# Edge aggregation in a graph network: one-hots made in place, TensorE's tests taken for two tiles, sums copied out by VectorE

## The edit

1. In both layers TensorE tests two tiles at once. If neither holds the end of a window, both are multiplied after one test of the bank; otherwise each goes through the old tests.
2. Layer 0: VectorE makes the one-hots of 7 tiles directly in the buffer that TensorE reads; no DMA copy.
3. Layer 1: ScalarE makes them there as relu(w - w * |column - target|), two instructions per tile.
4. Layer 1: VectorE copies a closed window's sums out of PSUM and makes the one-hot of the next window's first tile. The root is a shifted-integer guess with three Newton steps on VectorE. Loads of x and stores of the normalised rows go from ScalarE's queue to SyncE's.

```diff
@@ aggregate (layer 0)
-                @block.sync
-                def _(sp):
-                    ...
-                            sp.wait_ge(batch_mm, i * 2 + j)
-                            sp.dma_start(onehot[:, j * BATCH:(j + 1) * BATCH, :], hots(i)[:, j * BATCH:(j + 1) * BATCH, :]
-                                         ).then_inc(hot_in[j], 16)
...
+                    def hots(i, j):
+
+                        first = i * UN + j * BATCH
+                        if i > 0:
+                            dve.wait_ge(batch_mm, i * 2 + j)
+                        V.tensor_tensor(onehot[:, j * BATCH:(j + 1) * BATCH, :], near.to_broadcast([P, BATCH, WIN]),
+                                        dst_rel[:, first:first + BATCH].unsqueeze(2).to_broadcast([P, BATCH, WIN]),
+                                        ALU.is_equal).then_inc(hot_ready, 1)
...
                     for i in range(TURNS):
-                        if 0 < i < TURNS - 1:
-                            made(i + 1)
-                        if i < TURNS - 1:
-                            weights(i + 1)
-                        messages(i)
+                        for j in range(2):
+                            if i > 0:
+                                hots(i, j)
+                            if j == 1 and i < TURNS - 1:
+                                weights(i + 1)
+                            messages(i, j)
...
                     with pe.Fori(0, TURNS) as i:
                         ...
-                        for k in range(UN):
-                            ...
+                        for k in range(0, UN, 2):
+                            with pe.If((bits & (3 << k)) > 0):
+                                single(i, k, bits)
+                                single(i, k + 1, bits)
                             with pe.Else():
+                                bank = pe.snap(bank_reg, min_val=0, max_val=1)
+                                with pe.If(bank > 0):
+                                    added(i, k, i * UN + k, 1)
+                                    added(i, k + 1, i * UN + (k + 1), 1)
+                                with pe.Else():
+                                    added(i, k, i * UN + k, 0)
+                                    added(i, k + 1, i * UN + (k + 1), 0)
@@ aggregate_rows (layer 1; TensorE's loop changes in the same way)
                 @block.vector
...
+                        for w in range(WPB):
+                            q = b * WPB + w
+                            dve.wait_ge(closed, q + 1)
+                            for c in range(WPB):
+                                n = CHUNK + ZC if c == WPB - 1 else CHUNK
+                                ins = V.tensor_copy(r[w * WIN:(w + 1) * WIN, c * CHUNK:c * CHUNK + n],
+                                                    acc[c * WIN:(c + 1) * WIN, q % 2, 0:n])
+                            ins.then_inc(flushed, 1)
+                            next_hot(q + 3)
...
+                        v = s[:, 1:2]
+                        st.step(V.tensor_scalar_add(v, v, LN_EPS))
+                        st.step(V.tensor_scalar(guess, v.bitcast(i32), 1, None, ALU.logical_shift_right))
+                        st.step(V.tensor_scalar(guess, guess, -1, GUESS, ALU.mult, ALU.add))
+                        y = guess.bitcast(f32)
+                        for _ in range(3):
+                            st.step(V.scalar_tensor_tensor(part, y, v, y, ALU.mult, ALU.mult))
+                            st.step(V.tensor_scalar(part, part, -0.5, 1.5, ALU.mult, ALU.add))
+                            st.step(V.tensor_tensor(y, y, part, ALU.mult))
+                        V.tensor_tensor(v, v, y, ALU.mult)
+                        V.tensor_scalar(halves(x), row_ps, s[:, 0:1], y, ALU.subtract, ALU.mult).then_inc(norm_ready, 1)
...
                 @block.scalar
                 def _(act):
+                    for i in range(TURNS):
+                        for j in range(2):
+                            n, first = i * 2 + j, i * UN + j * BATCH
+                            if n > 0:
+                                act.wait_ge(hot_ready, n)
+                            for k in range(BATCH):
+                                ins = nc.scalar.activation(gaps[j][:, k, :], iota_f[:, 0:WIN], ACT.Abs,
+                                                           bias=neg_dst[:, first + k:first + k + 1])
+                            ins.then_inc(apart, 1)
+                            act.wait_ge(apart, n + 1)
+                            if i > 0:
+                                act.wait_ge(batch_mm, n)
+                            for k in range(BATCH):
+                                ins = nc.scalar.activation(onehot[:, j * BATCH + k, :], gaps[j][:, k, :], ACT.Relu,
+                                                           bias=ex[:, first + k:first + k + 1],
+                                                           scale=neg_ex[:, first + k:first + k + 1])
+                            ins.then_inc(hot_ready, 1)
```

More of the change, by code:

```diff
@@ L17 @@
 WIN_BITS = 6
-BIG_TURNS = 21
+GUESS = 0x5f3759df
 NW = NP // WIN
@@ L173, in gnn_ffn @@
                     + [wgf[:, NW * WIN:NW * WIN + ROW]])
[L174 to L179, removed]
         sg = tmp[0].rearrange("p (a n) -> p a n", a=AHEAD)
@@ L1363, in aggregate @@
             row_in = [sem(f"row_in{k}" + L) for k in range(RING)]
-            hot_in = [sem(f"hot_in{j}" + L) for j in range(2)]
-            msg_ready, hot_made, open_ready, tile_mm, open_mm, table_ready = (
-                sem(n + L) for n in ("msg", "hot_made", "open_hot", "tile_mm", "open_mm", "open_table"))
+            msg_ready, hot_ready, open_ready, tile_mm, open_mm, table_ready = (
+                sem(n + L) for n in ("msg", "hot_ready", "open_hot", "tile_mm", "open_mm", "open_table"))
             closed, flushed, zero_set, batch_mm, ex_set = (
@@ L1415, in weights, with messages @@
                         V.tensor_copy(ex_ps[i % 2], ex[:, i * UN:(i + 1) * UN, :]).then_inc(ex_set, 1)
-                    def messages(i):
-                        dve.wait_ge(ex_set, i + 2)
-                        for k in range(UN):
+                    def messages(i, j):
+                        if j == 0:
+                            dve.wait_ge(ex_set, i + 2)
+                        for k in range(j * BATCH, (j + 1) * BATCH):
                             dve.wait_ge(row_in[k], i * 16 + 16)
@@ L1426, in _ @@
                     dve.wait_ge(ex_set, 1)
-                    made(0)
+                    hots(0, 0)
+                    hots(0, 1)
                     weights(0)
@@ L1476, in _, with single @@
                     pe.reg_mov(bank_reg, 0)
+                    def single(i, k, bits):
+                        t = i * UN + k
+                        bank = pe.snap(bank_reg, min_val=0, max_val=1)
+                        with pe.If(bank > 0):
+                            added(i, k, t, 1)
+                        with pe.Else():
+                            added(i, k, t, 0)
+                        with pe.If((bits & (1 << k)) > 0):
+                            close()
+                            pe.load(regs, bend[0:1, ds(t, 2)])
+                            b0, b1 = [pe.snap(r, min_val=j, max_val=NW - 2 + j) for j, r in enumerate(regs)]
+                            with pe.Fori(b0 + 1, b1 + 1) as b:
+                                pe.reg_mov(bank_reg, b & 1)
+                                bank = pe.snap(bank_reg, min_val=0, max_val=1)
+                                with pe.If(bank > 0):
+                                    opened(b, k, t, 1)
+                                with pe.Else():
+                                    opened(b, k, t, 0)
+                                with pe.If(b1 > b):
+                                    close()
                     with pe.Fori(0, TURNS) as i:
@@ L1480, in _ @@
                         bits = pe.snap(bits_reg[0], min_val=0, max_val=(1 << UN) - 1)
[L1481 to L1485, removed]
-                            with pe.Else():
[L1487 to L1500, removed]
+                        for k in range(0, UN, 2):
+                            with pe.If((bits & (3 << k)) > 0):
+                                single(i, k, bits)
+                                single(i, k + 1, bits)
+                            with pe.Else():
+                                bank = pe.snap(bank_reg, min_val=0, max_val=1)
+                                with pe.If(bank > 0):
+                                    added(i, k, i * UN + k, 1)
+                                    added(i, k + 1, i * UN + (k + 1), 1)
+                                with pe.Else():
+                                    added(i, k, i * UN + k, 0)
+                                    added(i, k + 1, i * UN + (k + 1), 0)
                     close()
@@ L1537, in aggregate_rows @@
             row_in = [sem(f"row_in{k}" + L) for k in range(RING)]
[L1538 to L1544, removed]
```

(107 more changed lines are left out.)

57 lines of the change are left out of this document (2 added, 55 removed).

## What the kernel has to compute

```python
def gat_layer(x, W, a_src, a_dst, bias, src, dst, heads, out_c, concat):
    ...
    ex = jnp.exp(e - m[dst])
    z = jax.ops.segment_sum(ex, dst, num_segments=n)
    alpha = ex / (z[dst] + 1e-16)
    msg = h[src] * alpha[:, :, None]
    out = jax.ops.segment_sum(msg, dst, num_segments=n)
    ...
h = gat_layer(x, W1, ..., heads=8, out_c=96, concat=True)    # layer 0
h = jax.nn.elu(h)
out = gat_layer(h, W2, ..., heads=1, out_c=768, concat=False)  # layer 1
...
x = x + gnn(layernorm(x))      # and then layernorm(x) for the experts
```

## The kernel as it stood

| | |
|---|---|
| time, median of 3 runs | 2723.61 us (2719.73 to 2727.58) |
| profiled execution, its own time | 2723.45 us |
| its span | 2721.7 us |
| TensorE matmuls busy | 1941.9 us (71%) |
| VectorE busy | 1301.7 us (48%) |
| ScalarE busy | 531.6 us (20%) |
| GpSimd busy | 1160.4 us (43%) |
| bytes moved by DMA | 595.48 MB, mean 219 GB/s |

### Its profile

One profiled execution on the slowest core, in us unless ns is written; L12 is line 12 of the kernel. 1 busy time (PEld: TensorE's weight loads), 2 busy tenths in 40 slices (PEclk: granted clock), 3 DMA queues, 4 the chain that ended last, 5 costly groups with the idle time before them and its releaser, 6 DMA issues. The chain is left out here.

```text
span 2721.7 us, 35882 instructions
## 1 busy us (share of the span) xinstructions
PE 1941.9 (71%) x9881; PEld 1078.1 (40%) x9882; DVE 1301.7 (48%) x2598; ACT 531.6 (20%) x1147; POOL 1160.4 (43%) x1248
## 2 busy tenths in 40 slices
PE   2746778967777777765578947776777686999970
PEld 1324444533333333343344512222122275777750
DVE  7626567566666666685574084222122227111216
ACT  2500001211111111143122301101011130333332
POOL 5066652056666666501411256666666400111126
PEclk9968879979999989988899979999988885999985
DMA  5322321278888888752796989999999791445559
GB/s 177 107 46 57 88 45 38 88 256 301 296 289 298 293 307 297 264 193 87 178 269 148 285 285 323 312 322 314 320 321 319 258 317 36 148 162 163 162 177 402
DMA packets 189694, 595.48 MB, mean 219 GB/s; under 512 B 40674, under 2 KB 64205, under 8 KB 189363
## 3 DMA queue, kind: packets, MB, share of 16 engines
q0 software_dynamic: 87184, 374.94, 43.4%
q1 hardware_dynamic: 80690, 160.19, 17.3%
q10 hardware_dynamic: 21744, 59.49, 5.9%
HBM read 482.20 MB, written 86.62 MB: 209 GB/s over the span
## 5 line engine op out<-in xcount | busy, mean ns | idle before, releaser
L1655 PE MATMUL acc<-ring,work 128*64 128x384 f32 x880 | 213.0, 590 | 100.2 <-issue 86.1
L1445 PE MATMUL acc<-ring,work 128*64 128x384 f32 x880 | 207.9, 558 | 86.9 <-issue 62.3
L870 PE MATMUL acc<-wg,work 128*128 128x384 f32 x600 | 233.6, 532 | 29.3 <-issue 22.5
L1384 POOL DMA_INDIRECT ring<-feat_tab,src_t x196 | 185.8, 948 | 115.7 <-PE acc L1449 58.1
L1572 POOL DMA_INDIRECT ring<-feat_tab,src_t x196 | 186.0, 949 | 109.2 <-issue 46.2
L1187 PE MATMUL acc<-wg,work 128*128 128x384 f32 x600 | 213.8, 505 | 22.3 <-ACT work L1244 21.5
L1423 DVE TENSOR_TENSOR ring<-ring,mps 128x768 f32<-128x768 f32 x196 | 183.9, 952 | 88.0 <-DMA ring<-feat_tab,src_t 65.7
L820 POOL DMA_INDIRECT edges<-score_tab,src_p x168 | 165.8, 987 | 127.5 <-PE tps L858 59.4
L1449 PEld LDWEIGHTS acc<-edges,work 128*64 128x64 f32 x882 | 128.8, 147 | 184.9 <-issue 178.0
L870 PEld LDWEIGHTS acc<-wg,work 128*128 128x128 f32 x600 | 119.6, 210 | 104.2 <-issue 43.2
L1655 PEld LDWEIGHTS acc<-ring,work 128*64 128x64 f32 x880 | 63.8, 155 | 233.3 <-issue 216.6
(11 more groups left out here) (394 smaller groups left out, 3522.6 us busy)
## 6 DMA issues: line engine op xcount, KB each, us to landing
slot_out<-ring SPq DMA_DIRECT2D x57, 384.0 KB
feat_tab<-work ACTq DMA_DIRECT2D x50, 384.0 KB
work<-big SPq DMA_DIRECT2D x84, 224.0 KB
ring<-lo_rows SPq DMA_DIRECT2D x49, 256.0 KB
ring<-mid_norm SPq DMA_DIRECT2D x29, 384.0 KB
edges<-in_w_slow SPq DMA_DIRECT2D x28, 384.0 KB
edges<-in_w_hebb POOLq DMA_DIRECT2D x28, 384.0 KB, 7.2
edges<-in_w_fast POOLq DMA_DIRECT2D x28, 384.0 KB, 9.3
```

The costliest lines, as they stand in the source:

```text
L870: m = nc.tensor.matmul(acc[:, sl * 2 + c, 0:C // 2], xT[sl][:, k, :], wg[:, k, c * (C // 2):(c + 1) * (C // 2)], start=(k == 0), stop=(k = ...
L1384: pool.indirect_dma_start(rows[k][:, 0:C], None, feat_tab[0], bass.IndirectOffsetOnAxis(ap=src_t[:, t:t + 1], axis=0)).then_inc(row_in[k], 16)
L1445: m = nc.tensor.matmul(acc[c * WIN:(c + 1) * WIN, bank, 0:CHUNK], hot, row[:, c * CHUNK:(c + 1) * CHUNK], start=start, stop=True, skip_gro ...
L1655: m = nc.tensor.matmul(acc[c * WIN:(c + 1) * WIN, bank, 0:n], hot, row[:, c * CHUNK:c * CHUNK + n], start=start, stop=True, skip_group_che ...
```

## Measured

The kernel needs nearly the same time, 0.37% less.

The kernel after takes 2713.43 us (median of 5 runs, 2711.46 to 2715.42) against 2723.61 us before. The ratio is 0.9963, with a 95% interval of 0.9948 to 0.9977: about 10 us are gained, where 72 were predicted.

What follows compares the result with a forecast made beforehand. The prediction took the gathers' DMA transfers to bound both aggregations, with TensorE's tests adding pauses. Of 44 + 41 = 85 us for one-hot copies it counted 72: 2723.6 - 72 = 2652 us, range 2605 to 2703 us.

Steps and rivals of the forecast that it cites:

- The gathers' transfers set the pace: Both aggregations, about 1.47 us per tile: transfers set the pace, TensorE's tests add pauses; one-hots off DMA give 85 us.
- GpSimd's floor will bite before all is gained: GpSimd's gather issue: 948 ns plus a gap of about 0.24 us, 1.2 us per tile, limits the gain.
- The step from 85 to 72 us: Both aggregations: because of GpSimd's own floor, only 72 of the 85 us were counted as gained.
- I give the pair test nothing of its own: TensorE's tile loop: half the tests go in about three pairs of four; no time counted beyond following the gathers more closely.
- the kernel gets faster by over 0.3%: Whole kernel: the outcome given a chance of 0.84, against 0.08 for within 0.3% and 0.08 for slower.
- the term that was to carry it: Both layers: one-hots no longer copied by DMA, 12.8 MB per layer, 44 us in the first and 41 in the second.
- What comes in should hide: New work: ScalarE's one-hots, 0.5 us of 1.4 per tile, and VectorE's some 10 us of a 22 us block, cost nothing.
- The slower ending, at 2745 us: VectorE or batch-wise one-hots hold TensorE some 1.5 us at 49 windows per layer, longer loop code cancels DMA's gain; slower: 0.08.

## Looking back

### Why the prediction was wrong

**The main cause.** The transfers don't set the pace of the two aggregations, and transfers are what the change was reckoned to give back. With as much DMA traffic as the one-hots had, 25.7 MB, put back into the changed kernel as copies that nobody waits for, it took 2715.4 us instead of 2710.7: 4.7 us, where 85 were reckoned. What makes up most of the pace is the number of the gathers. GpSimd issues a gather every 1.252 us when nothing holds it, before as after; over 392 tiles that is 490 us of a layer's 580 to 590. Two more measurements bear on it. With a quarter of the bytes in each gather the first layer went from 586.3 to 576.8 us, though the DMA engines' busy share fell from 0.84 to 0.30. With half of the gathers left out, and half of the bytes with them, the second layer went from 578.6 to 382.7 us; the bytes alone count for little there, as the copies put back lengthened it by 3.4 us. In the first layer the number of gathers was never changed: that it holds the pace there is read from the spacings. That TensorE with its stops would take nearly as long there by itself is not excluded; two rows less in the ring of row buffers cost nothing there, which fits that as well.

**"The gathers' transfers set the pace" was the step that failed.** It was read from a DMA busy share of 0.87 to 0.90 at 292 to 315 GB/s. From it followed that the one-hots' 12.8 MB per layer would come back as 44 + 41 = 85 us, and the runs gave 4.7 us for this traffic. TensorE's waits for the copies to land, which that run leaves out, were some 7 us of its weight loads' idle time in 450 us of layer 1 before the change. Beside the busy share the prediction had the evidence against it: it named GpSimd's floor of 1.2 us per tile, close to the pace.

**"GpSimd's floor will bite before all is gained": right in kind, too late in the reckoning.** The floor was put at 948 ns + 0.24 us, and measured 1.252 us: the 36.7 us of issue gaps were spread over all 154 gathers of the row, where the waits list has 109 such gaps. The step from 85 to 72 us doesn't follow from that floor either: 41 or 44 us off a layer leave about 1.36 of the 1.47 us that were reckoned for a tile, still above 1.2. But the floor did not begin to bite on the way; three of four gathers stood on it before the change, with spacings of 1.255 us or less. What lay above it was 102 and 92 us of waits, and these don't consist of transfer time: they are 97 and 91 us after.

**"I give the pair test nothing of its own" was wrong too.** With the tests of every tile restored, and the rest of the change kept, the kernel took 2711.2 us beside 2710.2 us for the kernel before, a ratio of 1.0007 [0.9998, 1.0016] against 0.9963 [0.9949, 0.9977] with the pair test. That is about 12 us (7 to 16 by the intervals), the whole gain. A part of it shows behind the last gather, where TensorE has no gather to follow: the last closing of a window came 16.8 and 13.6 us after the start of the last gather of the two layers without the pair test, 11.0 and 8.0 us with it. Together with the copies' 5 us it is more than the 10 us of the change; with intervals of 0.1% on each ratio, whether the other parts cost something can't be told. So the forecast that the kernel gets faster by over 0.3% came true (0.37%) by luck: the term that was to carry it brought 5 us, and the one put at nothing about 12.

**"What comes in should hide" was not settled.** A one-hot takes ScalarE 335 + 427 ns, not twice 256, and ScalarE still waits for most of the layer. The waits list of the kernel after in layer 1, 1700 to 2150 us, has what it costs TensorE beside GpSimd's own waits (engine, line, releaser: us in total, times, longest):

```profile
PE acc L1660 <- ACT work L1745: 30.1, 14, 5.0
...
POOL ring L1569 <- PE acc L1660: 25.5, 25, 2.9
```

TensorE waited 30 us for ScalarE's one-hots in 450 us; how much of that reached the end was not tried. The slower ending, at 2745 us, did not come, and that time does not follow from its own terms: 49 windows of 1.5 us in two layers are 147 us, and 106 us (the 85 to be given back and 21 more) would already end there.

**What makes the waits above the floor is only partly settled.** A gather waits for TensorE to report a tile done, and TensorE falls behind in stops in which its instructions come some 0.7 us apart. In the main they don't come from the copies (put back: 3.5 us more per layer), nor from the tests and window changes (all taken out of the loop: 14 and 16 us less), nor in layer 1 from TensorE's columns (half of them: 6 us less), nor in layer 0 from the ring's depth (two rows less: no difference). In layer 1 they go when half of the gathers go. How a gather reaches into TensorE's instructions stays open; as half of the gathers are also half of the rows fetched, the runs don't tell which of the two it is. TensorE's instructions have little room beside it: six small ones more per tile made a layer 189 us longer.

### What to carry to other kernels

A high DMA busy share is not a bound: before counting freed bytes as time, look at the spacing of the issues, and see whether most of them follow each other at one fixed distance with nothing awaited. Where that distance, times their number, is most of the stage, fewer issues are what to try: half of them took 196 us off a layer here. Whether one gather of more rows costs less than two was not tried. A quarter of the bytes at the same number of issues shows at once what bytes are worth. And a faster loop on an engine that follows the gathers can show where they have ended: look behind the last one.

### What the runs showed of the hardware that was not expected

In layer 1 TensorE's stops reach register and branch instructions too. Between the first and the last gather of that layer in the changed kernel (with one more register operation per window), 84 of 2165 such records took 0.6 to 0.8 us each, where one mostly takes 0.03 to 0.2; with half of the gathers it was 3 of 2084, all at the start, where every tile is still gathered. In layer 0 of the changed kernel it was 14 of 2728, though the gathers wait there as often.

TensorE's reports come long after its records end. In layer 0 of the kernel after, where ScalarE does little else, its first copy of a closed window starts 6.1 us (median of 50) after the recorded end of the matmul that closes it, 8.0 us at most and 0.04 us at least. The Trainium skill, "Perfetto Trace Analysis", section "Tensor Engine Instruction (MATMUL, LD_WEIGHTS)", says that the profile's end of a matmul is estimated from the instruction's size and is not observed; the trace is in line with it: the reports come these microseconds after the recorded ends. Whether the work or the word of it is late is not told.

A gather of a quarter of the bytes has landed (the last of its 16 completion writes has ended) 2.30 us after the start of its issue (median in layer 0), a whole one of 393 KB after 4.14 us, with others on their way. The Trainium skill, "DMA: Bandwidth & Descriptors", section "Anatomy of one DMA — SWDGE (gpsimd) path", puts a transfer issued by GpSimd at about 2.0 us plus its bytes at 436 GB/s; estimates from it are 2.0 + 0.23 = 2.23 us and 2.0 + 0.90 = 2.90 us. The trace agrees for the small gather and is 1.2 us above it for the whole one.
